# A recurrent attention decoder: four-term state scan, candidate gate second, loop boundary moved, six steps a round

### What is the reference?

```python
def step(h, x_t):                                   # T = 128 steps, B = 8, H = 128
    hid = jnp.broadcast_to(h[:, None, :], (Bn, Sn, Hn))
    combined = jnp.concatenate([hid, enc_hiddens], axis=2)
    score = jnp.tanh(jnp.einsum('bsk,kh->bsh', combined, W_att))
    score = jnp.einsum('bsh,h->bs', score, V_att[:, 0])
    attn = jax.nn.softmax(score, axis=-1)
    context = jnp.einsum('bs,bsh->bh', attn, enc_hiddens)
    inp = jnp.concatenate([x_t, context], axis=1)
    gz, gr, gh = jnp.split(inp @ Wi + b, 3, axis=1)
    rz, rr, rh = jnp.split(h @ Uh, 3, axis=1)
    z = jax.nn.sigmoid(gz + rz)
    r = jax.nn.sigmoid(gr + rr)
    hh = jnp.tanh(gh + r * rh)
    h_new = z * h + (1.0 - z) * hh
    return (h_new, h_new)
```

### Which lines change?

The state scan gets four terms in a tile of its own, `mix_terms`, and subtracts them; the update gate's tanh is written straight into the scan's factors, and VectorE's subtract of one goes. The candidate gate (N) comes ahead of the update gate (Z) on TensorE and VectorE. On TensorE, the product of a half's state is issued at the end of the half before, so that the loop boundary follows it. A round of the loop holds six steps, and there are 21 rounds.

```diff
-        MIX = 3
+        MIX = 4
 ...
-                with e.Fori(0, S - 2, 2) as t:
-                    two_steps(t)
+                with e.Fori(0, (S - 2) // 6) as n:
+                    for more in range(0, 6, 2):
+                        two_steps(value(n * 6 + more))
 ...
 # GpSimd
-                    e.tensor_tensor(state[:, g, 0, :, 1], state[:, g, 0, :, MIX - 1], halves[:, :],
-                                    ALU.mult).then_inc(s_neg_h, 1)
+                    e.tensor_tensor(mix_terms[:, g, :, 1:3], state[:, g, 0, :, MIX - 1:MIX].broadcast_to([P, GB, 2]),
+                                    minus_halves[:, :].rearrange("p (b o) -> p b o", o=1).broadcast_to([P, GB, 2]),
+                                    ALU.mult).then_inc(s_old_h, 1)
 # TensorE
-                def half(att, upd):
-                    if att:
+                def half(att, upd, ahead):
+                    if att and upd:
                         g, t, k = att
-                        previous_state(g, k)
-                        if not upd:
 ...
-                        else:
-                            idle(g, 2)
+                        idle(g, 2)
                     if upd:
                         g, t, k = upd
                         prob_total(g, k)
                         gate(R, g)
+                        gate(N, g)
                         gate(Z, g)
-                        gate(N, g)
                     if att:
 ...
                         state_terms(g, k)
+                    if ahead:
+                        g, k = ahead
+                        previous_state(g, k)
 # ScalarE
-                        e.activation(tz[:, g, :], arg[:, g, 1, :, TERMS - 1], ACT.Tanh).then_inc(s_tz, 1)
+                        e.activation(mix_steps[:, g, :, 2], arg[:, g, 1, :, TERMS - 1], ACT.Tanh).then_inc(s_tz, 1)
                         e.wait_ge(s_newarg, k)
-                        e.activation(state[:, g, 0, :, 0], new_arg[:, g, :, 1], ACT.Tanh).then_inc(s_new, 1)
+                        e.activation(mix_terms[:, g, :, ::MIX - 1], new_arg[:, g, :, 1:2].broadcast_to([P, GB, 2]),
+                                     ACT.Tanh).then_inc(s_new, 1)
 # VectorE
                         scan_gate(g, R, k)
+                        scan_gate(g, N, k)
                         scan_gate(g, Z, k)
-                        scan_gate(g, N, k)
 ...
-                        e.wait_ge(s_neg_h, k)
-                        e.wait_ge(s_tz, k)
-                        e.tensor_scalar(mix_steps[:, g, :, MIX - 1], tz[:, g, :], 1.0, None, ALU.subtract).then_inc(s_share, 1)
+                        e.wait_ge(s_old_h, k)
 ...
-                        e.wait_ge(s_share, k)
-                        both = state[:, g, 0, :, :].rearrange("p b n -> p (b n)")
-                        e.tensor_tensor_scan(both, mix_steps[:, g, :, :].rearrange("p b n -> p (b n)"), both, 0.0,
-                                             ALU.mult, ALU.add).then_inc(s_state[0], 1)
+                        e.tensor_tensor_scan(state[:, g, 0, :, :].rearrange("p b n -> p (b n)"),
+                                             mix_steps[:, g, :, :].rearrange("p b n -> p (b n)"),
+                                             mix_terms[:, g, :, :].rearrange("p b n -> p (b n)"), 0.0,
+                                             ALU.mult, ALU.subtract).then_inc(s_state[0], 1)
```

More of the change, by code:

```diff
@@ L1062, in build_block @@
         mix_steps = sb("mix_steps", [P, GROUPS, GB, MIX])
+        mix_terms = sb("mix_terms", [P, GROUPS, GB, MIX])
+        minus_halves = sb("minus_halves", [P, GB])
         s_select = sem("s_select")
         s_state = [sem(f"s_state{i}") for i in range(PARTS)]
-        s_neg_h = sem("s_neg_h")
+        s_old_h = sem("s_old_h")
         s_kept = sem("s_kept")
@@ L1114, in _ @@
                 e.memset(steps[:, :, :, PARTS:PARTS + 1], 0.0)
-                e.memset(mix_steps[:, :, :, 1:2], 1.0)
+                e.memset(mix_steps[:, :, :, 1:2], -1.0)
+                e.memset(mix_steps[:, :, :, MIX - 1:MIX], 1.0)
+                e.memset(minus_halves[:, :], -0.5)
                 e.affine_select(out=other_batch[:, :], in_=other_batch[:, :], compare_op=ALU.is_ge, fill=-1e30,
@@ L1123, in _ @@
                     e.tensor_scalar(state[:, g, 0, :, MIX - 1], cond, -2.0, 1.0, ALU.mult, ALU.mult).then_inc(s_state[0], 1)
-                    e.tensor_scalar(state[:, g, 0, :, 1], cond, -1.0, 1.0, ALU.mult, ALU.mult).then_inc(s_neg_h, 1)
+                    for i in (1, 2):
+                        last = e.tensor_scalar(mix_terms[:, g, :, i], cond, 1.0, 1.0, ALU.mult, ALU.mult)
+                    last.then_inc(s_old_h, 1)
                 second_remainder(e, 0)
@@ L1157, in build_block @@
             reset = sbc("reset", [P, GROUPS, GB, 2])
-            tz = sbc("tz", [P, GROUPS, GB])
             new_arg = sbc("new_arg", [P, GROUPS, GB, 2])
@@ L1179, in build_block @@
             s_new = sem("s_new")
-            s_share = sem("s_share")
             hp_ps = [pair[2 + g][:, HALF - GB:HALF] for g in range(GROUPS)]
@@ L1211, in two_steps @@
                     t1 = value(t + 1)
[L1212 to L1216, removed]
-                K_END = S * GROUPS
-                half((0, 0, 1), None)
-                with e.Fori(0, S - 2, 2) as t:
-                    two_steps(t)
[L1222 to L1225, removed]
+                    k = [value(t * GROUPS + n) for n in range(7)]
+                    half((1, t, k[2]), (0, t, k[1]), (0, k[3]))
+                    half((0, t1, k[3]), (1, t, k[2]), (1, k[4]))
+                    half((1, t1, k[4]), (0, t1, k[3]), (0, k[5]))
+                    half((0, value(t + 2), k[5]), (1, t1, k[4]), (1, k[6]))
+                K_END = S * GROUPS
+                half((0, 0, 1), None, (1, 2))
+                with e.Fori(0, (S - 2) // 6) as n:
+                    for more in range(0, 6, 2):
+                        two_steps(value(n * 6 + more))
+                half((1, S - 2, K_END - 2), (0, S - 2, K_END - 3), (0, K_END - 1))
+                half((0, S - 1, K_END - 1), (1, S - 2, K_END - 2), (1, K_END))
+                half((1, S - 1, K_END), (0, S - 1, K_END - 1), None)
+                half(None, (1, S - 1, K_END), None)
             block = mem_c.enter_context(nc.Block())
@@ L1310, in idle, with half @@
                                  start=True, stop=True)
-                def half(att, upd):
-                    if att:
+                def half(att, upd, ahead):
+                    if att and upd:
                         g, t, k = att
-                        previous_state(g, k)
-                        if not upd:
-                            e.wait_ge(s_reset_zero, 2 * GROUPS)
-                            idle(g, 10)
-                            e.wait_ge(s_others, GROUPS)
-                        else:
-                            idle(g, 2)
+                        idle(g, 2)
                     if upd:
@@ L1333, in half @@
                         state_terms(g, k)
+                    if ahead:
+                        g, k = ahead
+                        previous_state(g, k)
+                previous_state(0, 1)
+                e.wait_ge(s_reset_zero, 2 * GROUPS)
+                idle(0, 10)
+                e.wait_ge(s_others, GROUPS)
                 all_steps(e, half)
```

### What does the profiler show before the change?

The page is one execution under the profiler, slowest core; times in us unless marked ns, Lnnn a source line. Parts: engine busy times, 40 slices in busy tenths (PEclk is TensorE's granted clock), DMA queues, the critical chain, the costliest instruction groups (busy, mean ns, idle before and its releaser), DMA issues. The chain is left out here.

```text
span 1091.7 us, 62318 instructions
## 1 busy us (share of the span) xinstructions
PE 953.2 (87%) x24871; PEld 770.9 (71%) x24872; DVE 809.1 (74%) x4268; ACT 610.3 (56%) x2240; POOL 243.7 (22%) x724
## 2 busy tenths in 40 slices
PE   5776539999369999999999999999999999999972
PEld 3554415555138888888888888888888888888861
DVE  4888553444458888888888888888888888888877
ACT  4343213333126666666666666666666666667640
POOL 3443163666511111111111111111111111111110
PEclk9798569999779999999999999999999999999985
DMA  9700822111100000000000000000000000000000
GB/s 290 249 1 1 96 99 37 35 34 29 50 4 2 0 0 0 0 0 0 0 0 0 0 0 0 0 0 0 0 0 0 0 0 0 0 0 0 0 2 19
DMA packets 31603, 25.88 MB, mean 24 GB/s; under 512 B 10205, under 2 KB 24426, under 8 KB 31322
## 3 DMA queue, kind: packets, MB, share of 16 engines
q1 hardware_dynamic: 30074, 22.49, 8.1%
q0 software_dynamic: 1504, 3.09, 0.9%
HBM read 19.91 MB, written 5.66 MB: 23 GB/s over the span
## 5 line engine op out<-in xcount | busy, mean ns | idle before, releaser
L1284 PE MATMUL pair<-prob,enc_gate 128*128 128x24 bf16 x9216 | 271.9, 183 | 0.0
L1284 PEld LDWEIGHTS pair<-prob,enc_gate 128*128 128x128 bf16 x9216 | 250.7, 96 | 4.1
L1236 POOL TENSOR_TENSOR hall<-state,halves 128x4 f32 (+1 forms) x256 | 52.2, 204 | 648.6 <-DVE state L1433 648.6
L1346 ACT ACTIVATE bent<-enc_pre,hp 128x128 f32<-128x128 f32 x512 | 177.7, 394 | 8.4
L1369 DVE TENSOR_TENSOR prob<-prob 128x16 f32<-128x16 f32 x512 | 89.9, 176 | 70.9 <-ACT prob L1361 62.1
L1309 PE MATMUL pair<-enc_gate,ident_bf 128*128 128x384 bf16 x526 | 126.6, 323 | 0.0
L1302 PEld LDWEIGHTS pair<-V_rows,bent 128*32 128x32 f32 x8192 | 120.9, 111 | 0.0
L1395 DVE TENSOR_TENSOR args<-enc_pre,hp 128x256 f32<-128x256 f32 x256 | 108.9, 426 | 13.4 <-ACT hp L1343 13.0
L1302 PE MATMUL pair<-V_rows,bent 128*32 128x1 f32 x8192 | 115.6, 171 | 0.0
L1293 PE MATMUL pair<-bent,V_rows 128*32 128x128 f32 x2048 | 109.1, 285 | 1.6
L1348 ACT ACTIVATE bent<-args 128x256 f32<-128x256 f32 x256 | 102.4, 400 | 0.1
(11 more groups left out here) (244 smaller groups left out, 1683.1 us busy)
## 6 DMA issues: line engine op xcount, KB each, us to landing
W_sb<-in_L_ffn_W_dram SPq DMA_DIRECT2D x8, 1024.0 KB, 9.4
rows<-slots_in SPq DMA_DIRECT2D x31, 64.5 KB, 1.8
slots_in<-zeros SPq DMA_DIRECT2D x1, 1984.0 KB, 20.4
moe_g<-in_L_ffn_gamma_dram SPq DMA_DIRECT2D x1, 1024.0 KB, 20.0
moe_b<-in_L_ffn_beta_dram SPq DMA_DIRECT2D x1, 1024.0 KB, 13.3
gathered<-y_tok SPq DMA_DIRECT2D x8, 128.0 KB, 2.6
resid<-in_x_dram SPq DMA_DIRECT2D x1, 512.0 KB, 4.5
ctx_tok<-in_ctx_dram SPq DMA_DIRECT2D x1, 512.0 KB, 5.7
```

The costliest lines, as they stand in the source:

```text
L1284: last = e.matmul(gate_copies(c, g), enc_gate[:, g * CHUNKS + q, i, at:at + H], parts.broadcast_to([P, COPIES, PARTS, GB]), start=False, s ...
L1346: e.activation(bent[:, g, j, :], enc_pre[:, g * GB + j, :], ACT.Tanh, bias=hp[:, g, j:j + 1])
```

### How fast was the old version?

| | before |
|---|---|
| median of 3 runs | 1093.68 us (1093.43 to 1096.57) |
| profiled execution: its own time | 1093.53 us |
| profiled execution: span | 1091.7 us |
| busy: PE, PEld | 953.2, 770.9 us |
| busy: DVE, ACT, POOL | 809.1, 610.3, 243.7 us |
| mean granted TensorE clock | 0.937 |
| decoder: first and last score maximum (L1427) start | 332.4 and 1052.8 us, 254 of them recorded |

### Did it help?

The kernel now needs 14.1% more time.

The kernel after the change takes 1265.54 us (median of 4 runs, 1244.30 to 1283.39). Against the kernel before, 1094.44 us on the same chip, the ratio is 1.1414 with a 95% interval of 1.1327 to 1.1501: slower by 14%.

What follows compares the result with a forecast made beforehand. TensorE's order was taken to bound each decoder half step of about 2.8 us. The terms summed as 1093.7 - 14 + 3 - 1, about 1081.5 us, range 1073 to 1092.

Steps and rivals of the forecast that it cites:

- strongest rival: TensorE's tripled decoder loop body leaves its instruction buffer: 21 stalls of 1.8 us, about 38 us, near 1120 us; slower 0.17.
- The 14 us for it: At TensorE's decoder loop boundary, 0.25 us lost on the path at each of 63 boundaries, 12 to 15.5 us, counted as saved.
- The step on the scan: In the decoder, candidate gate second and one VectorE subtract dropped: new state some 0.1 us earlier, worth 0 to 3 us.
- 42 of 63 boundaries going: In TensorE's decoder loop, 42 boundaries vanish; the other 21 lie behind L1249 and cost about 2 us in all.

### Why was the prediction wrong?

Predicted were 1081.5 us (1073 to 1092); measured were 1265.54 us.

**The main cause: TensorE's loop of six steps does not stay in its instruction buffer.** A round of six steps holds 2,232 recorded matmuls and weight loads. With it the instruction queue fetched 238 blocks in the run, with rounds of two 12 and with rounds of four 18. Against the 18, the 220 more are 10 to 11 blocks of 16.4 KB a round. At each end of a round TensorE stood still for about 3 us at the branch and about 2 us again in the gate matmuls. In the round that was followed it then ran at a granted clock of 0.50 for some 18 us, in which a half took 4.02 us instead of 2.80, and lost 11 us in all; over the rounds of the profiled execution the loss was 10 us on average. Going back to rounds of two steps, with everything else of the change kept, gave 1085.43 us, 0.990 of the time before. Putting TensorE alone into rounds of six in the old kernel gave 1278.49 us, 1.168. So neither the boundary's place nor the other engines nor the scan make the loss. The Trainium skill, page "Runtime: NRT & Kernel Launch", section "Instruction fetch mechanics", states that TensorE's buffer holds 128 KiB, 2048 instructions, refilled in blocks of 16 KiB, and that a taken branch to a target outside the current window of two blocks waits for a fetch. The runs agree with the size: 1,488 recorded matmuls and loads stayed and 2,232 did not. They do not agree with a window of two blocks, an estimated 512 instructions by the page's 256 a block, since bodies of 744 and 1,488 stayed; the measurement decides.

**The step that failed.** The sum had no term for fetching code: it took TensorE's loop body to stay in its instruction buffer at three times the size. The prediction named the refetch as its strongest rival and gave slower a chance of 0.17, but put beside it only the 12 fetches seen before. Those came from a body of a third of the size and say nothing of one three times as large; that body could have been counted from the profile, 93 matmuls and 93 loads a half. The rival's price was too small as well: 38 us, by one landing of 1.8 us a round, against 171 us between the medians. A round has two stalls, of 3.1 to 3.6 us and of 1.7 to 2.3 us, and the fall of the clock that they bring, which had no price, cost about as much as the stalls: 5.6 of the 11 us in the round that was followed.

**The gain without that was near the forecast in size, in part by luck, and wrong in its split.** The sum gave 12 us, and with rounds of two the change took off 1.04%, 11.4 us. Nearly all of it was put down to the loop boundary, of which moving it behind the Wh_neg product should leave 0.1 us of 0.25. The 14 us for it were too many: the half behind the old boundary was 0.05 us shorter than the others (2.75 us against 2.80), so that a round took 11.38 us where four ordinary halves take 11.20, 0.18 us a boundary or 11.3 us in all. And moved alone it brought only 0.2% (1095.09 us): the idle matmuls came 0.44 us behind the product instead of 0.14, the gates behind them came 0.15 us late, and the half that holds the boundary still took 2.96 us against 2.80 to 2.81. With the earlier state the same move left 0.33 us, gates 0.05 us late and a half of 2.79. There the state was ready 0.18 us ahead of the product, here 0.05 us. That this is why the idle matmuls start earlier there is argued from these rows; no run tested it by itself.

**The step on the scan came near alone and failed in company.** It said that an earlier state is worth 0 to 3 us since TensorE is hardly waiting for it. Alone, the scan and the gate order made the kernel no faster (1099.93 us, 1.003; why it is 0.26% slower was not traced). Together with the moved boundary they brought most of the gain: 0.990 against 0.998 without them.

**Fewer boundaries were not needed.** The prediction counted on 42 of 63 boundaries going. Once hidden, 63 of them (0.990 of the time before) cost no more than 31 (0.989).

### What carries over to other kernels?

Before a loop body on TensorE is unrolled, count its matmuls and weight loads, with two of each for a float32 matmul as the trace records them, and compare with a body that is known to stay; the packets of the instruction queue show at once whether it did. A stall in issue cost twice on TensorE here, once as a stall and once as the lower clock behind it, so price it with both. Where two changes act on the same seam, such as a loop's branch and the wait just ahead of it, measure them together as well as singly: here one alone brought 0.2%, the other made the kernel 0.3% slower, and both together brought 1.0%.

### What did the runs show of the hardware?

- Four steps (1,488 matmuls and loads) stayed in TensorE's instruction buffer over 31 rounds, with 18 fetches of about 16 KB in the whole run; six steps (2,232) were fetched anew each round, 10 to 11 blocks a time.
- A branch back to code that is no longer there stopped TensorE for 3.1 to 3.6 us in the kernel after, and for 3.3 to 3.9 us in the old kernel with TensorE in rounds of six. A second stop followed in the same half, of 1.7 to 2.3 us and of 1.0 to 2.1 us.
- In the round that was followed, the granted clock was 1.00 (2.4 GHz) for the 0.81 us between the two stops, 0.50 (1.2 GHz) from the second stop (719.06) to about 739 us, with TensorE busy from 721.29 on, and then 1.00 again. In the old kernel with TensorE in rounds of six it stood at 0.50 already between the two stops (714.32 to 716.07).
- With the code still there, a branch back ahead of the Wh_neg product brought that product 0.34 us behind the load before it instead of 0.09. Behind the product, it brought the idle matmuls 0.44 us behind it where the state was ready 0.05 us ahead (the half took 2.96 us), and 0.33 us where the state was ready 0.18 us ahead (2.79 us), instead of 0.14 to 0.16.
